# Eight of sixteen low one-hot rows made on ScalarE from distances and a Relu

## The edit

VectorE's compare covers rows 0 to 7 only. For rows 8 to 15 ScalarE computes the distance |lo - n|, one instruction for each row, and then Relu(1 - distance), which is one where the number equals n and zero elsewhere. The Relu writes straight into ohl, beside the copy of the compared rows, so that each half of ohl is now two instructions. In slots with k = 1 the eight distances stand between the query squares and the gates (the Gelu); in the others they stand right before the rows.

```diff
+    LD = 8
-        lo_iota = sb("lo_iota", [P, LO, P], BF16)
+        lo_iota = sb("lo_iota", [P, LD, P], BF16)
+        lo_minus = sb("lo_minus", [P, LO])
-        ohlb = sb("ohlb", [P, LO, P], BF16)
+        ohlb = sb("ohlb", [P, LD, P], BF16)
+        lo_far = sb("lo_far", [P, LO - LD, P], BF16)
...
# VectorE, setup
+            for n in range(LD, LO):
+                V.memset(lo_minus[:, n:n + 1], -float(n))
# VectorE, slot
-                    V.tensor_tensor(ohlb[:, :, :], lo_t[:, :].unsqueeze(1).broadcast_to([P, LO, P]),
+                    V.tensor_tensor(ohlb[:, :, :], lo_t[:, :].unsqueeze(1).broadcast_to([P, LD, P]),
                                     lo_iota[:, :, :], ALU.is_equal).then_inc(S["ohlb"], 1)
...
# ScalarE
+            def low_distances(ts):
+                ac.wait_ge(S["t3"], ts + 1)
+                for n in range(LD, LO):
+                    last = C.activation(lo_far[:, n - LD, :], lo_t[:, :], ACT.Abs, bias=lo_minus[:, n:n + 1])
+                last.then_inc(S["far"], 1)
+
             def low_rows(ts):
+                ac.wait_ge(S["far"], ts + 1)
                 ac.wait_ge(S["ohlb"], ts + 1)
                 ac.wait_ge(S["sctp"], ts)
                 for n in range(2):
-                    copy(by_half(ohl, n), by_half(ohlb, n)).then_inc(S["ohl"], 1)
+                    copy(by_half(ohl[:, 0:LD, :], n), by_half(ohlb[:, :, :], n))
+                    C.activation(by_half(ohl[:, LD:LO, :], n), by_half(lo_far[:, :, :], n), ACT.Relu,
+                                 bias=1.0, scale=-1.0).then_inc(S["ohl"], 1)
...
                 if q_on:
                     query_squares(t0)
+                if sc_on and q_on and k == 1:
+                    low_distances(ts)
                 if q_on and k == 1:
                     gates(t0)
...
                 if sc_on and (k == 0 or not q_on):
+                    low_distances(ts)
                     low_rows(ts)
```

More of the change, by code:

```diff
@@ L221, in tower_program @@
             "key", "first", "lt", "mask", "second", "base", "based", "rel", "cand", "clamp", "wfirst", "wlt", "wmask", "wsecond",
-            "dec", "wexp", "hl", "wsum", "wrec", "wn", "t3p", "t3", "ohlb", "ohl", "ohw", "sctp", "sct",
+            "dec", "wexp", "hl", "wsum", "wrec", "wn", "t3p", "t3", "ohlb", "far", "ohl", "ohw", "sctp", "sct",
             "act", "actTp", "actT", "mix", "res")}
@@ L250, in by_half @@
         def by_half(rows_of, n):
-            return rows_of[:, :, :].rearrange("p l (g s m) -> p (l g) s m", g=GRP, s=2)[:, :, n, :]
+            return rows_of.rearrange("p l (g s m) -> p (l g) s m", g=GRP, s=2)[:, :, n, :]
         def triples(on):
@@ L446, in _ @@
             G.iota(idx_iota[:, :], [[1, PK]], 0, 0)
-            G.iota(lo_iota[:, :, :], [[1, LO], [0, P]], 0, 0,
+            G.iota(lo_iota[:, :, :], [[1, LD], [0, P]], 0, 0,
                    allow_small_or_imprecise_dtypes=True).then_inc(pc, 1)
```

## The computation

```python
h = take(tok_weight, x)                        # 2048 tokens, D = 128
h = h + attn(layernorm(h))                     # slice attention, batches of 256 tokens
# feed-forward, per token and head:
sc0, ix0 = top_k(s0, 16); sc1, ix1 = top_k(s1, 16)       # s0, s1: scores against 64 keys each
cs = (sc0[:, None] + sc1[None, :]).reshape(256)
ci = (ix0[:, None] + ix1[None, :]).reshape(256)          # expert number, 0 to 126
fs, pos = top_k(cs, 16); fi = ci[pos]; w = softmax(fs)
inner = h . expert_down[fi]
out = sum(gelu(inner) * w * expert_up[fi])               # over heads and picks
```

## Baseline

| what | value |
|---|---|
| median of 3 runs | 424.86 us (424.42 to 426.35) |
| the profiled execution: its time, its span | 423.5 us, 421.7 us |
| mean granted TensorE clock | 0.771 of full speed |
| busy, share of the span: VectorE (DVE) | 327.0 us, 78% |
| busy: TensorE (PE) | 281.2 us, 67% |
| busy: GpSimd (POOL) | 278.6 us, 66% |
| busy: ScalarE (ACT) | 180.1 us, 43% |
| chain that ended last, by engine | DVE 36%, PE 25%, POOL 13%, ACT 12%, issue 10% |

### One profiled run, no edit

One profiled execution on the slowest core, in us unless ns is written; L12 is line 12 of the kernel. 1 busy time (PEld: TensorE's weight loads), 2 busy tenths in 40 slices (PEclk: granted clock), 3 DMA queues, 4 the chain that ended last, 5 costly groups with the idle time before them and its releaser, 6 DMA issues.

```text
span 421.7 us, 8296 instructions
## 1 busy us (share of the span) xinstructions
PE 281.2 (67%) x2641; PEld 213.9 (51%) x2641; DVE 327.0 (78%) x1452; ACT 180.1 (43%) x392; POOL 278.6 (66%) x316
## 2 busy tenths in 40 slices
PE   1978785876576786678667877787678564642351
PEld 0555553554455575556555655475556453532340
DVE  1884226586879979998999899989987989999830
ACT  1032135244345554555455554555455444542430
POOL 4665167487838785878488849884978588774400
PEclk9995585666588859987998898759887886665675
DMA  6210000000000001100110011001100110100111
GB/s 118 60 26 25 0 2 1 2 2 0 2 1 14 0 2 20 19 3 2 19 19 0 0 19 19 0 0 19 19 0 0 21 19 1 20 5 16 19 20 25
DMA packets 25361, 5.86 MB, mean 14 GB/s; under 512 B 19445, under 2 KB 24822, under 8 KB 25335
## 3 DMA queue, kind: packets, MB, share of 16 engines
q1 hardware_dynamic: 23988, 4.10, 5.5%
q0 software_dynamic: 512, 1.05, 1.0%
q10 hardware_dynamic: 834, 0.40, 0.4%
HBM read 3.44 MB, written 2.10 MB: 13 GB/s over the span
## 4 chain that ended last, share of the span: by engine, by line
DVE 36%; PE 25%; POOL 13%; ACT 12%; issue 10%; DMA 2%; DVEq 0%; POOLq 0%; ACTq 0%
DVE best L640 5%; ACT ohl L1218 3%; DVE key L710 3%; POOL q_rs L370 3%; DVE win L672 3%; PE pQ L1048 3%; PE pS L1053 2%; DVE win L679 2%; POOL keym L404 2%; POOL q L374 2%; PE pT L1035 2%; PE pB L1019 2%; DVE ohlb L762 2%; DVE ohw L754 2%; ACT L1283 2%
## 5 line engine op out<-in xcount | busy, mean ns | idle before, releaser
L1035 PE MATMUL pT<-ohl,ohw 128*32 128x64 f32 x1024 | 49.9, 375 | 37.4 <-ACT ohl L1218 37.4
L1035 PEld LDWEIGHTS pT<-ohl,ohw 128*32 128x32 f32 x1024 | 44.7, 178 | 41.7 <-issue 28.1
L404 POOL TENSOR_TENSOR keym<-key,keylt 128x1024 f32<-128x1024 f32 x16 | 37.6, 2351 | 34.4 <-DVE keylt L649 34.4
L391 POOL TENSOR_TENSOR q_rn<-q_ss,mhalf_c 128x16 f32<-128x16 f32 x16 | 47.0, 2934 | 6.5 <-DVE q_ss L700 6.5
L1218 ACT ACTIVATE ohl<-ohlb 128x1024 f32<-128x1024 bf16 x32 | 31.9, 1045 | 32.4 <-DVE ohlb L762 32.4
L374 POOL TENSOR_TENSOR q<-q_r,b_sb 128x512 f32<-128x512 f32 x16 | 23.2, 1449 | 26.7 <-DVE q_r L705 26.7
L370 POOL TENSOR_TENSOR q_rs<-q_ss,mhalf_c 128x8 f32<-128x8 f32 x16 | 30.1, 1882 | 12.0 <-DVE q_ss L694 12.0
L645 DVE MAX8 best<-keym 128x8 f32<-128x64 f32 x256 | 35.3, 210 | 2.4 <-POOL keym L404 2.4
L1077 PE MATMUL pS<-kb,q_nT 64*128 64x128 f32 x256 | 28.5, 387 | 12.0 <-DVE q_r L705 8.9
L640 DVE MAX8 best<-key 128x8 f32<-128x64 f32 x256 | 33.9, 209 | 0.0
L356 POOL TENSOR_TENSOR cand<-rel 128x128 int32<-128x128 int32 (+4 forms) x80 | 32.3, 437 | 1.3
(11 more groups left out here) (197 smaller groups left out, 757.3 us busy)
## 6 DMA issues: line engine op xcount, KB each, us to landing
scratch<-sct SPq DMA_DIRECT2D x64, 16.0 KB, 1.9
wacc<-scratch SPq DMA_DIRECT2D x16, 64.0 KB, 1.8
out_dram<-res SPq DMA_DIRECT2D x16, 64.0 KB, 1.6
wqT_sb<-ffn_wqT_dram ACTq DMA_DIRECT2D x1, 256.0 KB
wx_sb<-wx_dram SPq DMA_DIRECT2D x1, 256.0 KB
h_all<-tok_dram,ids_sb POOLq DMA_INDIRECT x16, 2.6
wout_sb<-woutT_dram SPq DMA_DIRECT2D x1, 256.0 KB
wfxT_sb<-wfxT_dram SPq DMA_DIRECT2D x1, 256.0 KB
```

Of the source, the lines that this page charges most:

```text
L391: G.tensor_tensor(q_rn[:, :], q_ss2[:, :], mhalf_c[:, :], ALU.pow).then_inc(F["rn"], 1)
L404: G.tensor_tensor(keym[:, :, :], key[:, :, :], keylt[:, :, :], ALU.mult).then_inc(S["mask"], 1)
L1035: last = T.matmul(pT[32 * j:32 * j + 32, c * GRP * LO:(c + 1) * GRP * LO], ohw[:, :, first:P:P // GRP], ohl[:, :, first:P:P // GRP].rearra ...
```

## A guess before measuring

The prediction took no single engine to bound the kernel. Its terms, +2.5 us (k = 1 slots), -2 us (k = 0) and -2.8 us (last six), summed to about -2.3 us: 422.6 us, range 419.5 to 427.0.

## On the chip

The edit cost 1.2% of the run time.

The changed kernel takes 429.05 us (median of 20 runs, 425.97 to 432.45), the kernel before 424.64 us (median of 20 runs on the same chips, 422.08 to 428.12). The ratio is 1.0116, 95% interval 1.0091 to 1.0141: slower by about 4.9 us. The profiled execution has a span of 427.6 us, against 421.7 us before.

A forecast was written before the change was run, and what follows sets the result against it.

The forecast's parts named there:

- The slip of the table load in the k = 1 slots: Seven k = 1 attention slots: 2.2 us of distances in a 1.74 us wait delay the Gelu table load 0.4 us; plus 2.5 us.
- What follows the slip: k = 1 attention slots: a_stT slips with the table loads; VectorE waits for what follows, so its saved 0.6 us does not help.
- The k = 0 slots: Seven k = 0 attention slots: distances fit ScalarE's 2.65 us idle, compare ends 0.6 us earlier, ohl 0.3 us longer; minus 2 us.
- The last slots: Last six slots without attention: shorter compare on or near the chain gives 0.9 us once, 0.3 to 0.6 in five; minus 2.8.
- The way to the other side: Slower case: 0.35 us distances, k = 1 slots slip 1.1 us each, k = 0 gain nothing; about 429.8 us; slower by over 0.5%: 0.15.
- The clock as the only cause: Experiments' theory, whole kernel: granted TensorE clock falls at worse moments, and not the change's instructions cost the time; no chance given.

The follow-up runs named there:

- four and four: Changed kernel with, in the six k = 1 query-stage slots, four distances ahead of the table load and four later: 424.11 us against 426.14 us, ratio 0.991.

## Looking back

### Why the prediction was wrong

The main cause of the measured +1.16% is where the eight distances stand in the slots with k = 1: ahead of ScalarE's Gelu table load, 2.44 us of work in a wait of 1.5 to 1.7 us. With the distances alone added there to the kernel before, it took 431.13 against 425.31 us (ratio 1.0153). With the same distances in two groups of four, one ahead of the table load and one behind the eviction that follows it (a_stT), the changed kernel took 424.11 against 426.14 us (ratio 0.991).

*The slip of the table load in the k = 1 slots, forecast at 0.4 us in each of seven slots, plus 2.5 us (0.4 times seven is 2.8).* This is the step that failed. The mechanism, eight distances in a wait too short for them, was right, and the term was mis-sized: the k = 1 slots with attention grew by 6.97 us in the trace. This term decided the outcome: with it at 2.5 us and the other two terms as they came out (-0.28 and -0.61 us) the forecast would have been about 426.5 us, inside the range. Eight distances took 2.44 us, not 2.2 us; I had scaled them from four query squares that read PSUM, 1.14 us for four. The query squares start one every 0.26 us and the distances one every 0.29 us. The Trainium skill, "ScalarE: Activation LUTs", section "What ACT_TABLE_LOAD costs", gives an activation with a pointer bias about 280 ns and 0.833 ns an element, with 93 ns of overlap between neighbours; an estimate by that for 128 elements is 387 ns for one and 294 ns from one to the next. The trace agrees: 397 ns for one, 2.44 us for eight. From the query squares to the table load it was 3.47 or 3.48 us in every one of these slots, against 2.62 to 2.88 us before: a slip of 0.70 us on average. The scatter stage and attention meet in five slots with k = 1, not in seven. This alone is 3.52 us. It repeats: summed over the five slots, the way from the query squares to the table load was 17.37 to 17.39 us in all three kernels with the eight distances there, and 13.86 to 14.63 us in the four others.

*What follows the slip was left out.* The prediction had ohl grow from 2.0 to 2.3 us, but put that into the k = 0 slots only. In the k = 1 slots ohl lies between a_smx and y, and the growth shows whole: 0.18 us in each, 0.92 us in the five. A further 2.5 us of the 6.97 us lies in stretches that depend on TensorE: +1.67 us from hi_t to the query squares, and +0.86 us from the table load to a_smx. In the slot at 180 us the granted clock was 0.61 (180.0 to 182.0 us) and then 0.50 of full speed ahead of and under the query squares, where it was 1.00 before, and 0.50 in the 2 us behind the table loads, where it was 0.70. Of the +1.67 us no run shows that the distances cause it: with four and four, in a kernel faster than before, the same stretch was still 1.13 us longer than before. So about 4.4 us of the 6.97 us are shown to be the change's, and the rest goes with the clock and may be no more than how one execution fell.

*The k = 0 slots, forecast at minus 2 us in seven slots because the distances would fit in ScalarE's wait of 2.65 us.* They fitted, but only up to the end of the old compare, and five such slots have scatter and attention, not seven. The compare ended 0.54 us earlier, but the distances ended later still, 0.24 us behind it, so ohl began when the distances let it. The exponential started 0.1 us sooner, counted from the copy ahead of the distances (5.05 us against 5.17 us), and VectorE's wait for it grew from 0.30 to 0.90 us. Four such slots gave 0.28 us in this trace and the fifth nothing. Two other kernels with the same code in these four gave 2.11 and 1.16 us, so one trace sizes this term only to within 1 or 2 us. That the distances ended last, behind the compare, shows in the rows of the changed kernel; without any distances ohl waited for the compare.

*The last slots, forecast at minus 2.8 us because ScalarE would be idle long enough.* They gave 0.61 us. In the slot where the old compare stood in the chain with 1.94 us, the instruction went from 2.01 to 1.48 us, 0.53 us less and not 0.9. In the first of the six the distances ran from 338.99 to 341.42 us while the compare had ended at 340.39 us; scatter and scores then came later, and the slot grew by 0.8 us. From the next slot on the stretch shrank from 76.47 to 75.06 us, half of the forecast. The gain in these slots, as in those with k = 0, is small: with the new form in all but the six k = 1 slots the kernel took 422.75 against 425.31 us (ratio 0.9952).

*The way to the other side.* It was named: distances of 0.35 us each, a slip of 1.1 us and nothing gained at k = 0, for 429.8 us. The measured 429.05 us lies near it, and that is in part luck: the distances took 0.29 us each and the slip was 0.70 us in five slots, not 1.1 us in seven, while the part that goes through TensorE came in addition and the last slots gave 0.6 us, not 2.8. The chance of 0.15 for it was too low: the forecast needed a 1.74 us wait to take 2.2 us of work at hardly any cost, on the chain, in every such slot.

The clock as the only cause is ruled out. Between 137 and 330 us the mean granted clock was 0.84 in the kernel before and 0.81 in the changed one, but also 0.81 in the faster kernel that keeps the old form in the six k = 1 slots, and 0.79 in the faster one with the two groups of four. It may still cost something: of the four kernels without the slip, the two with the lower clock, these same two, took 113.67 and 115.02 us for the five k = 1 slots, the other two 111.55 and 111.82 us.

What TensorE and its clock did around the two table loads is seen in one k = 1 slot. First how long TensorE waited for a_stT, the eviction behind them, before and then in the changed kernel:

```profile
228.75 0.69 PE L985 MATMUL pC<-a_stT,mqk 64*64 64x128 f32 x4 [2.57 <-ACT a_stT L1218]
232.25 0.69 PE L990 MATMUL pC<-a_stT,mqk 64*64 64x128 f32 x4 [3.18 <-ACT a_stT L1223]
```

Then windows of the same slot. The columns are the window in us, its length, busy us (instructions) of PE, PEld, DVE, ACT and POOL, PE clock, DMA share and GB/s. The kernel before:

```profile
226.40:228.20 1.80, 0.00 (x0) 0.00 (x0) 1.80 (x6) 1.76 (x4) 1.80 (x2) 1.00 0.00 0
228.20:230.00 1.80, 1.25 (x16) 0.90 (x20) 1.30 (x10) 0.40 (x2) 1.71 (x1) 0.57 0.00 0
...
232.00:235.00 3.00, 2.74 (x32) 2.39 (x32) 2.66 (x15) 2.68 (x5) 2.75 (x9) 0.50 0.00 0
235.00:238.00 3.00, 2.02 (x23) 1.39 (x19) 2.86 (x12) 2.29 (x7) 2.56 (x2) 0.96 0.00 0
```

The changed kernel, the same slot (about 3 to 4 us later in its span):

```profile
230.00:231.70 1.70, 0.00 (x0) 0.00 (x0) 1.70 (x9) 1.67 (x3) 1.70 (x2) 0.98 0.00 0
231.70:233.50 1.80, 1.25 (x16) 0.90 (x20) 1.29 (x7) 0.40 (x2) 0.99 (x2) 0.50 0.00 0
...
238.00:241.00 3.00, 1.99 (x20) 1.29 (x13) 2.86 (x13) 2.97 (x8) 2.56 (x4) 0.50 0.00 0
241.00:244.00 3.00, 3.00 (x43) 2.63 (x45) 2.22 (x7) 0.00 (x0) 2.34 (x2) 0.50 0.00 0
```

In both TensorE does nothing during ScalarE's second table load, and the granted clock then falls from 1.0 to 0.5, that is from 2.4 to 1.2 GHz. Before, it was back at 0.96 some seven us after the fall began; in the changed kernel it was still 0.50 twelve us after, through the attention's output matmuls and the scatter. The slip is not what sets off this longer stretch: 9 to 12 us after the start of the second table load the clock was 0.50 in three of the five slots of the changed kernel, in two of the kernel before, and in all five of the faster kernel with four and four.

### What to carry to other kernels

Work that is moved onto an engine with a low busy share costs nothing only if each piece is shorter than the wait that it is put in; compare it with the one wait, at the place in program order where it will stand, and with the new end of what that wait was for, since the change may shorten that too. If it does not fit in one wait, split it over two: here four instructions ahead of the table load and four behind the eviction turned 1.2% slower into 0.9% faster (0.5% by the medians of all runs), with the same work. Count also the instructions that the move adds elsewhere on the chain, in every kind of slot, and count the slots: the forecast had seven of each kind where there were five.

### What the runs showed of the hardware

An activation of 128 x 128 with a different bias pointer each time took 397 ns and started every 0.29 us, so eight of them cost 2.44 us for what VectorE compares in 0.54 us more (1.22 us for 2,048 bf16 elements a partition, 0.68 us for 1,024). Abs and Relu brought no table load: there are eight Gelu loads and eight Exp loads behind them, of 1,283 ns each, before and after, and one more load at the start. The Trainium skill, "ScalarE: Activation LUTs", section "Table sets: the hidden batching unit", says that relu, copy, identity and abs are in every set, and the trace agrees.

Not expected was what stands behind ScalarE's table loads on TensorE: in the slot shown above it waited 2.57 us for the eviction behind them in the kernel before, and 3.18 us in the changed one, and its clock was at the low level for much of the rest of the slot. In all 35 such slots of the seven traces the granted clock was 0.50 from 3.3 to 6 us after the second load began. The output matmuls of attention (pB) took 0.71 us for four at the high level in one slot of the kernel before, and 1.22 us at the low level in the same slot of the changed one.
